# A spectral convolution: two images pass the threshold together in 512-wide instructions, and f1 and f6 hold one pair of images each

## The diff under test

Step 3 handles two images at one r in a round (`pair_3`: two neighbouring PSUM banks), so that each threshold instruction covers two banks with 512 columns; there are half as many of them, and still 512 rounds. A group n is now 4 tiles of 128 columns from both images (2 halves each). f1 and f6 hold one pair of images, 32 groups, in the room that held two images. Group n of the next pair is written into the places that step 2 (for f6: step 4) has just read, so the layout alternates from pair to pair: in odd pairs the 128 columns that a weight load reads in steps 2 and 4 lie 128 f16 elements apart (`f1_tiles`, `f6_tile`), in even pairs side by side. Odd pairs use a second copy of W with its columns permuted. Step 1 runs 33 groups ahead instead of 17, steps 4 and 5 33 and 34 behind instead of 18 and 19. Loads of x for step 1 are two DMAs of 256 KB instead of one of 512 KB. The lists of ScalarE, VectorE and GpSimd are reordered.

```diff
-    RPG = R // G
-    OB = C // CA
+    PAIR = 2 * G
     PO = P * C
     CPC = 2
...
-    AT_1, AT_2, AT_4, AT_5 = G + 1, 1, -(G + 2), -(G + 3)
-    AT_X_HI, AT_X_LO = AT_1 + 3, AT_1 + 2
-    TAIL = G + 6
+    AT_1, AT_2, AT_4, AT_5 = R + 1, 1, -(R + 1), -(R + 2)
+    AT_X_HI, AT_X_LO = AT_1 + 3, AT_1 + 3
+    TAIL = R + 5
     ALL = B * G
...
+    pairs_v = x.rearrange("(e b) (t cb ca) (a h) w -> e cb (ca a) (b t) (h w)", b=2, t=HALF, ca=CA, a=R)
...
-        f1hi = sb("f1hi", [L, 2, R, CB, CA], f16)
-        f1lo = sb("f1lo", [L, 2, R, CB, CA], f16)
-        f2hi = sb("f2hi", [L, 2, RPG, HALF, L], f16)
-        f2lo = sb("f2lo", [L, 2, RPG, HALF, L], f16)
-        over = sb("over", [L, FR, RPG, C], f32)
-        under = sb("under", [L, FR, RPG, C], f32)
-        f6 = sb("f6", [L, 2, RPG, C], f32)
-        f6hi = sb("f6hi", [L, 2, OB, R, CA], f16)
-        f6lo = sb("f6lo", [L, 2, OB, R, CA], f16)
+        f1hi = sb("f1hi", [L, R * BANK], f16)
+        f1lo = sb("f1lo", [L, R * BANK], f16)
+        f2hi = sb("f2hi", [L, 2, 2, HALF, L], f16)
+        f2lo = sb("f2lo", [L, 2, 2, HALF, L], f16)
+        over = sb("over", [L, FR, 2, C], f32)
+        under = sb("under", [L, FR, 2, C], f32)
+        f6 = sb("f6", [L, 2, BANK], f32)
+        f6hi = sb("f6hi", [L, R * BANK], f16)
+        f6lo = sb("f6lo", [L, R * BANK], f16)
...
-        wThi = sb("wThi", [L, HALF, PO], f16)
-        wTlo = sb("wTlo", [L, HALF, PO], f16)
...
-        S3 = (2, 3, 4, 5)
+        S3 = (2, 4)
...
+        def pair_3(m):
+            return ps[:, S3[m % 2]:S3[m % 2] + 2, :]
+        def f1_tiles(t, m):
+            if m // R % 2 == 0:
+                return t[:].rearrange("p (r t c) -> p r t c", r=R, t=TPB)[:, m % R, :, :]
+            return t[:].rearrange("p (c r t) -> p r t c", r=R, t=TPB)[:, m % R, :, :]
+        def f1_place(t, n):
+            if n // PAIR % 2 == 0:
+                return t[:].rearrange("p (r t g a) -> p r t g a", r=R, t=TPB, a=CA)[:, :, :, n % PAIR, :]
+            return t[:].rearrange("p (g a r t) -> p g a r t", r=R, t=TPB, a=CA)[:, n % PAIR, :, :, :]
+        def f1_source(n):
+            order = "j (t a r) -> j r t a" if n // PAIR % 2 == 0 else "j (t a r) -> j a r t"
+            return ps[:, bank_1(n), :].rearrange(order, t=TPB, r=R)
+        def f6_by_r(m):
+            return m // R % 2 == 1
+        def f6_place(t, m):
+            if f6_by_r(m):
+                return t[:].rearrange("p (r a b x) -> p r a b x", r=R, a=CA, b=2)[:, m % R, :, :, :]
+            return t[:].rearrange("p (x r a) -> p x r a", r=R, a=CA)[:, :, m % R, :]
+        def f6_source(m):
+            f6_m = f6[:, m % 2, :]
+            if f6_by_r(m):
+                return f6_m.rearrange("p (b a x) -> p a b x", a=CA, b=2)
+            return f6_m.rearrange("p (x a) -> p x a", a=CA)
+        def wT_part(t, half, p):
+            return t[:, 1, half, p * C:(p + 1) * C].rearrange("c (a x) -> c a x", a=CA)
+        def wT_source(half, p):
+            return ps[:, W_BANK + half, p * C:(p + 1) * C].rearrange("c (x a) -> c a x", a=CA)
+        def f6_tile(t, n, tile):
+            if f6_by_r(n):
+                return t[:].rearrange("p (r a g t) -> p g t (r a)", r=R, a=CA, t=TPB)[:, n % PAIR, tile, :]
+            return t[:].rearrange("p (g t r a) -> p g t (r a)", r=R, a=CA, t=TPB)[:, n % PAIR, tile, :]
...
-                b, k, q = chunk(n)
+                pair, g = divmod(n, PAIR)
+                slot = n // CPC % XS
                 wait_count(sp, xlo_ready, n + CPC - CPC * XS)
-                sp.dma_start(xin[:, k % XS, :, :], x_v[b, :, q, :]).then_inc(xin_in[k % XS], 16)
+                for c in range(CPC):
+                    sp.dma_start(xin[:, slot, c, :, :], pairs_v[pair, g + c]).then_inc(xin_in[slot], 16)
...
-            def step2(n):
-                b, g = divmod(n, G)
-                if g == 0:
-                    pe.wait_ge(f1lo_ready, n + G)
-                wait_count(pe, f2lo_ready, n)
+            def step2(m):
+                if m % R == 0:
+                    pe.wait_ge(f1lo_ready, m + PAIR)
+                wait_count(pe, f2lo_ready, m)
                 for t in range(TPB):
-                    r, half = g * RPG + t // HALF, t % HALF
                     for part in (f1hi, f1lo):
-                        mm = nc.tensor.matmul(
-                            ps[:, S2, t * L:(t + 1) * L],
-                            part[:, b % 2, r, half * CB // 2:(half + 1) * CB // 2, :].rearrange("p b a -> p (b a)"),
-                            h128h[:], start=(part is f1hi), stop=(part is f1lo))
+                        mm = nc.tensor.matmul(ps[:, S2, t * L:(t + 1) * L], f1_tiles(part, m)[:, t, :], h128h[:],
+                                              start=(part is f1hi), stop=(part is f1lo))
                 mm.then_inc(step2_done, 1)
-            def step3(n, k):
-                r = n * RPG + k
-                bank = ps[:, S3[r % 4], :]
-                wait_count(pe, low_ready, r - 3)
-                if k == 0:
-                    pe.wait_ge(f2lo_ready, n + 1)
+            def step3(m, image):
+                bank = pair_3(m)[:, image, :]
+                whi, wlo = wThi[:, int(f6_by_r(m)), :, :], wTlo[:, int(f6_by_r(m)), :, :]
+                if image == 0:
+                    wait_count(pe, low_ready, m - 1)
+                    pe.wait_ge(f2lo_ready, m + 1)
                 for half in range(HALF):
-                    nc.tensor.matmul(bank, f2hi[:, n % 2, k, half, :], wTlo[:, half, :], start=(half == 0), stop=False)
-                    nc.tensor.matmul(bank, f2hi[:, n % 2, k, half, :], wThi[:, half, :], start=False, stop=False)
+                    nc.tensor.matmul(bank, f2hi[:, m % 2, image, half, :], wlo[:, half, :],
+                                     start=(half == 0), stop=False)
+                    nc.tensor.matmul(bank, f2hi[:, m % 2, image, half, :], whi[:, half, :], start=False, stop=False)
                 for half in range(HALF):
-                    mm = nc.tensor.matmul(bank, f2lo[:, n % 2, k, half, :], wThi[:, half, :],
+                    mm = nc.tensor.matmul(bank, f2lo[:, m % 2, image, half, :], whi[:, half, :],
                                           start=False, stop=(half == HALF - 1))
-                mm.then_inc(step3_done, 1)
+                if image == 1:
+                    mm.then_inc(step3_done, 1)
             def step4(n):
-                b, g = divmod(n, G)
-                if g == 0:
-                    pe.wait_ge(f6lo_ready, n + G)
+                if n % PAIR == 0:
+                    pe.wait_ge(f6lo_ready, n + R)
                 wait_count(pe, f7lo_ready, n - 2 if n > DRAIN_4 else n)
                 for t in range(TPB):
                     for part in (f6hi, f6lo):
-                        mm = nc.tensor.matmul(ps[:, bank_4(n), t * L:(t + 1) * L],
-                                              part[:, b % 2, g * TPB + t, :, :].rearrange("i r o -> i (r o)"),
-                                              h128h[:], start=(part is f6hi), stop=(part is f6lo))
+                        mm = nc.tensor.matmul(ps[:, bank_4(n), t * L:(t + 1) * L], f6_tile(part, n, t), h128h[:],
+                                              start=(part is f6hi), stop=(part is f6lo))
                 mm.then_inc(step4_done, 1)
...
-            for n in range(CONSTS_AT, G):
+            nc.tensor.transpose(ps[:, VT_BANK, 0:L], vt_nat, ident).then_inc(vt_turned, 1)
+            for n in range(CONSTS_AT, R):
                 step1(n)
             pe.wait_ge(h_ready, 2)
             step2(0)
-            step1(G)
-            pe.wait_ge(wT_ready, 1)
+            step1(R)
+            pe.wait_ge(wT_ready, 1 + P * HALF)
             pe.wait_ge(vt_ready, 2)
...
             def f1_hi(n):
-                b, g = divmod(n, G)
                 act.wait_ge(step1_done, n + 1)
-                nc.scalar.copy(f1hi[:, b % 2, :, g * TPB:(g + 1) * TPB, :].rearrange("j r cb ca -> j r (cb ca)"),
-                               ps[:, bank_1(n), :].rearrange("j (q r) -> j r q", r=R)).then_inc(f1hi_ready, 1)
+                nc.scalar.copy(f1_place(f1hi, n), f1_source(n)).then_inc(f1hi_ready, 1)
...
-            def from_step3(n, k):
-                r = n * RPG + k
-                at = r % R
-                bank = ps[:, S3[r % 4], :]
-                if k == 0:
-                    wait_count(act, f6_ready, n + 1 - FR)
-                act.wait_ge(step3_done, r + 1)
-                nc.scalar.activation(bank[:, 0:C], bank[:, 0:C], ACT.Copy, scale=vt[:, 0, 0, at:at + 1])
-                nc.scalar.activation(over[:, n % FR, k, :], bank[:, C:2 * C], ACT.Relu,
-                                     scale=vt[:, 0, 1, at:at + 1], bias=neg_vt[:, 1, 1, at:at + 1])
-                nc.scalar.activation(under[:, n % FR, k, :], bank[:, C:2 * C], ACT.Relu,
-                                     scale=neg_vt[:, 0, 1, at:at + 1],
-                                     bias=neg_vt[:, 1, 1, at:at + 1]).then_inc(f4_ready, 1)
```

(193 more changed lines are left out.)

25 lines of the change are left out of this document (8 added, 17 removed).

## The computation

```python
def ref(x, v, W, T):      # x (32, 256, 64, 64) f32; v, T (2, 64, 64); W (2, 256, 256); H is the 64x64 Hadamard matrix
    f1 = jnp.einsum('bchw,wk->bchk', x, H)
    f2 = jnp.einsum('bchw,hk->bckw', f1, H)
    f3 = v[:, None, None, :, :] * f2[None]
    f4 = jnp.einsum('poc,pbchw->pbohw', W, f3)
    f5 = jnp.sign(f4) * jnp.maximum(jnp.abs(f4) - T[:, None, None, :, :], 0.0)
    f6 = f5.sum(axis=0)
    f7 = jnp.einsum('bchw,wk->bchk', f6, H) / n
    f8 = jnp.einsum('bchw,hk->bckw', f7, H) / n
    return f8 + x
```

## The kernel as it stood

| | before |
|---|---|
| median of 3 runs | 2503.91 us (2503.27 to 2505.43) |
| profiled execution: time, span | 2505.37 us, 2503.6 us |
| ACT busy | 2379.4 us (95%) |
| PE busy | 2345.0 us (94%) |
| DVE busy | 2173.8 us (87%) |
| POOL busy | 2080.1 us (83%) |
| chain that ended last | POOL 33%, PE 25%, ACT 17%, DVE 16%, issue 8% |

### One profiled run, no edit

How to read it: one execution, slowest core, us unless ns; L and a number is a source line. 1 busy time by engine, 2 the same in 40 slices (tenths; PEclk the granted TensorE clock), 3 DMA queues, 4 the chain that set the end, 5 groups by cost and what they waited for, 6 DMA issues and landing times.

```text
span 2503.6 us, 54169 instructions
## 1 busy us (share of the span) xinstructions
PE 2345.0 (94%) x19465; PEld 1396.3 (56%) x19465; DVE 2173.8 (87%) x4098; ACT 2379.4 (95%) x5127; POOL 2080.1 (83%) x2052
## 2 busy tenths in 40 slices
PE   6999999999999999999999999999999999999995
PEld 4455555555555555555555555555555555555553
DVE  5789888888888888888888888888888888888885
ACT  7999999999999999999999999999999999999983
POOL 6988888888888888888888888888888888888862
PEclk8999999999999999999999999999999999999998
DMA  5255555555555555555555555555555555555546
GB/s 140 77 168 158 173 166 164 176 157 175 165 165 175 158 175 163 167 173 158 176 162 168 171 159 177 160 169 170 160 177 159 171 168 161 177 158 173 144 118 176
DMA packets 800312, 407.01 MB, mean 163 GB/s; under 512 B 12464, under 2 KB 800048, under 8 KB 800048
## 3 DMA queue, kind: packets, MB, share of 16 engines
q1 hardware_dynamic: 800048, 403.56, 54.6%
HBM read 269.29 MB, written 134.22 MB: 161 GB/s over the span
## 4 chain that ended last, share of the span: by engine, by line
POOL 33%; PE 25%; ACT 17%; DVE 16%; issue 8%; DMA 0%; SPq 0%; ACTq 0%
POOL f L454 12%; POOL xlo L446 11%; POOL f6lo L471 10%; DVE f7lo L399 7%; PE ps L203 6%; ACT over L318 6%; ACT under L320 5%; DVE over L386 5%; PE ps L242 5%; PE ps L231 5%; PE ps L228 5%; PE ps L229 5%; ACT ps L317 4%; DVE over L393 4%; POOL f6hi L464 1%
## 5 line engine op out<-in xcount | busy, mean ns | idle before, releaser
L454 POOL TENSOR_TENSOR f<-over,under 128x512 f32<-128x512 f32 x512 | 652.1, 1274 | 368.7 <-DVE over L393 368.7
L228 PE MATMUL ps<-wTlo,f2hi 128*128 128x512 f16 x2048 | 776.6, 379 | 8.7 <-DVE f2lo L378 8.6
L229 PE MATMUL ps<-wThi,f2hi 128*128 128x512 f16 x2048 | 776.6, 379 | 0.0
L386 DVE SCALAR_TENSOR_TENSOR over<-ps,vt,over 128x256 f32<-128x256 f32 x1024 | 495.0, 483 | 279.6 <-ACT under L320 259.4
L231 PE MATMUL ps<-wThi,f2lo 128*128 128x512 f16 x2048 | 609.6, 379 | 0.0
L446 POOL TENSOR_TENSOR xlo<-xin,xhi 128x512 f16<-128x512 f32 x512 | 594.4, 1162 | 10.8 <-ACT xhi L295 10.8
L471 POOL TENSOR_TENSOR f6lo<-f,f6hi 128x512 f16<-128x512 f32 x512 | 594.4, 1161 | 0.1
L320 ACT ACTIVATE under<-ps,neg_vt 128x256 f32<-128x256 f32 x1024 | 583.2, 570 | 0.0
L318 ACT ACTIVATE over<-ps,neg_vt,vt 128x256 f32<-128x256 f32 x1024 | 576.3, 563 | 0.0
L317 ACT ACTIVATE ps<-ps,vt 128x256 f32<-128x256 f32 x1024 | 463.6, 453 | 73.9 <-PE ps L231 57.5
L393 DVE SCALAR_TENSOR_TENSOR over<-ps,neg_vt,over 128x256 f32<-128x256 f32 x1024 | 486.3, 475 | 0.7
(11 more groups left out here) (33 smaller groups left out, 3635.9 us busy)
## 6 DMA issues: line engine op xcount, KB each, us to landing
xin<-in_x_dram SPq DMA_DIRECT2D x256, 512.0 KB, 4.3
xy<-in_x_dram SPq DMA_DIRECT2D x256, 512.0 KB, 6.4
out_dram<-xy SPq DMA_DIRECT2D x256, 512.0 KB, 5.4
under<-in_W_dram SPq DMA_DIRECT2D x2, 256.0 KB, 3.0
h<-in_h_outer_dram SPq DMA_DIRECT2D x1, 64.0 KB, 1.7
ident<-in_eye_dram SPq DMA_DIRECT2D x1, 64.0 KB, 5.5
h<-in_h_inner_dram SPq DMA_DIRECT2D x1, 64.0 KB, 4.0
h32q<-in_h_outer_dram SPq DMA_DIRECT2D x4, 16.0 KB, 3.1
```

The lines of the kernel that those rows point to most:

```text
L228: nc.tensor.matmul(bank, f2hi[:, n % 2, k, half, :], wTlo[:, half, :], start=(half == 0), stop=False)
L229: nc.tensor.matmul(bank, f2hi[:, n % 2, k, half, :], wThi[:, half, :], start=False, stop=False)
L386: nc.vector.scalar_tensor_tensor(over[:, n % FR, k, :], ps[:, S3[r % 4], 0:C], vt[:, 1, 0, at:at + 1], over[:, n % FR, k, :], ALU.max, ALU ...
L454: nc.gpsimd.tensor_tensor(f6[:, n % 2, :, :].rearrange("i k o -> i (k o)"), over[:, n % FR, :, :].rearrange("i k o -> i (k o)"), under[:, ...
```

## On the chip

Slower: a run takes 10.9% more time than it did.

The changed kernel takes 2776.88 us (2774.58 to 2777.67), the kernel before 2503.92 us: a ratio of 1.109, 95% interval [1.107, 1.111], 10.9% slower. First, the page after: busy time by engine, and the chain of waits that ended last.

What follows compares the result with a forecast made beforehand. The prediction took TensorE to become the limit at 4.35 to 4.37 us a round. 512 rounds give 2232 us; plus 84 for the ends, plus 67 for deeper ends, less 11 for shorter rounds: 2372 us, range 2325 to 2480.

Steps and rivals of the forecast that it cites:

- ACT set the pace before: Steady rounds of the kernel before: ACT busy 4.61 of 4.73 us, GpSimd and TensorE waiting behind it.
- merging its threshold instructions relieves it: ACT's six 256-wide threshold instructions become three: 2.54 us a round become 1.81, so ACT needs about 3.9 us.
- The sum: Whole kernel: 2232 us of rounds, 84 of old ends, 67 more at the ends, less 11, make 2372 us.
- 67 us more at the ends: Fill and drain: pipeline 16 groups deeper at either end, 1.4 us a group in the fill, 2.8 in the drain.
- the term for GpSimd: GpSimd in each round: its work was to stay at 133.52 / 33 = 4.05 us.
- The failing step: TensorE in each round: its work was to stay at 4.73 less 0.38 us of waiting, 4.35 us.
- the strongest way to the other side: Odd pairs, weights 256 bytes apart: eight loads each 0.055 us longer, 4.8 us a round, about 2590 us; slower: 0.15.
- the 0.3 us of slack that the forecast left GpSimd: GpSimd in each round: 4.05 us of work beside a TensorE round of 4.35 to 4.37 us.
- The small loss: Start of step 4 in a pair: waits for the complete f6, once in 32 rounds, called smaller, no size given.

## Afterwards

### Why the prediction was wrong

The main cause of the slowdown: in each round, one of steps 2 and 4 loads its weights from addresses 256 bytes apart, and while those loads run (0.93 us instead of about 0.45) the instructions of ScalarE, VectorE and GpSimd beside them take about 0.8 us longer. With f1 and f6 read from contiguous blocks, and everything else as changed, the kernel took 2350.1 us instead of 2776.9. Point by point:

- That ACT set the pace before and that merging its threshold instructions relieves it: borne out. With contiguous loads, the wide `under` instruction takes 777 ns where two of 570 ns stood, ACT is busy for 4.10 us a round instead of 4.61 (3.9 was expected), and the kernel is 6.1% faster than before.
- The sum, 512 rounds of 4.35 to 4.37 us and 67 us more at the ends, 2372 us: close for a kernel without strided loads. That one ran rounds of about 4.37 us (1216 weight loads, 38 a round, in 140 us) and took 2350 us, 22 us less. In part that is luck, by the term for GpSimd (below).
- The failing step: the weight loads of steps 2 and 4 were put in the sum at their old cost, and at none for the other engines, though nothing in the trace before showed a strided one. The prediction named them as the strongest way to the other side, at 0.055 us each, 4.8 us a round and 2590 us, with a chance of 0.15 for slower.
- What that rival got right: TensorE. Eight strided loads cost it 0.93 - 0.45 = 0.48 us, 0.06 each, and its round in an odd pair was 4.86 to 4.89 us.
- What it missed: the loads are paid by all engines. "GpSimd keeps its work, 4.05 us a round" is the term that was mis-sized. Its four operations went from 4.21 to 5.03 us by their means and, back to back in an odd pair, to 5.17 us a round, so GpSimd, not TensorE, set the pace. Against the kernel with contiguous loads their sum is 0.833 us a round longer, 427 us in 512 rounds, and the measured difference is 427 us.
- That all of it counts has a second reason, in the same term. Even with contiguous loads GpSimd takes 4.36 to 4.37 us from round to round with practically no wait for another engine, as long as TensorE, and the chain that ended last is 70% GpSimd. Its instructions are as long as before, but the change reorders them. Before, the subtraction `f` (over - under) was followed by the `f6lo` (low part of the split) of the round before, which started 0.05 us before `f` ended. Now it is followed by the `f6hi` (high part) made from it, which starts 0.13 us after `f` has ended, and `f6lo` starts 0.08 us after `f6hi`. These idle times summed to 0.2 us on the page before and to 67.4 + 41.0 us on the page after, 0.21 us a round; with the lost overlap that is the 0.3 us between 4.05 and 4.36. So the 0.3 us of slack that the forecast left GpSimd was not there, with or without strided loads.
- The small loss "where f6 of a pair must be complete before step 4 begins" came out larger, as a consequence: GpSimd fell about 0.3 us a round behind TensorE, and TensorE waited 106.5 us in all at the 16 heads, up to 7.4 us each. With contiguous loads these waits summed to 14.8 us. The one looked at closely had TensorE's granted clock at 0.74 over 20 us, where it was 1.00 in the 40 us before.
- Strided loads as such are not enough: the changed kernel with the distance halved to 128 bytes took 2472.5 us, with GpSimd's `f` at 1273 ns, and the kernel before with 128 bytes throughout took 2513.8 us, 0.4% more than without.
- Neither depth nor handover is the cause: a kernel with f6 in blocks and f1 in rows of 272 instead of 256 bytes keeps both, regroups f1 as intended, and took 2354.9 us; at 256 bytes it took 2558.2 us (it also had a second copy of W, made once at the start).

What stays open is why loads 256 bytes apart hold up the other engines while loads 128 bytes apart do not, and whether other multiples of 256 bytes do the same. The order of GpSimd's list as before was not tried with contiguous loads. No kernel with f6 in padded rows was tried either, so no complete kernel that computes the reference's result was shown at 2355 us.

### What to carry to other kernels

When a change turns a contiguous operand of TensorE into a strided one, count the byte distance first and try rows with a few unused elements: here 8 of them, 272 bytes instead of 256, took away nearly all of the cost. A price for one engine is not enough: look in the timeline whether the instructions of other engines that overlap in time got longer, because the mean of a group only shows a mixture of normal and stalled ones. An engine's busy time a round is not the shortest round that it can run: when a list is reordered so that each instruction uses the result of the one before it, gaps come on top, here 0.3 us. And where the strongest rival rests on something that no row shows, it deserves a larger chance than a guess, here 0.15, gives it.

### What the runs showed of the hardware

- Duration of a weight load of 128 f16 columns by distance: 98 ns at 2 bytes, 113 at 8, 148 at 16, 149 at 32 and 64, 199 at 128, 261 at 256, but 146 at 272. Eight load and matmul pairs start over about 0.45 us up to 8 bytes, about 0.49 us at 16 to 64 and 272, 0.70 us at 128 and 0.93 us at 256.
- The Trainium skill (SBUF — State Buffer, Door 1: The DMA port swizzle) describes lines of 16 bytes that want two hits each. Up to 64 bytes the runs mostly agree: a load is a little longer at 8 bytes (113 ns for 98), but eight pairs take no longer, and from 16 bytes on they do. The further rises at 128 and 256 bytes (199 and 261 ns) and the 146 ns at 272 bytes show that more than the crossing of lines is at work.
- The Trainium skill (SBUF — State Buffer, Who interferes with whom) says that "PE and ACT never wait on anyone". Here ACT's `under` took 1576 ns beside loads 256 bytes apart and 780 ns beside loads 272 bytes apart, with the same operands. The measurement decides: beside loads of this pattern instructions of ScalarE, VectorE (`xy`: 1559 and 680 ns) and GpSimd (`f`: 1686 and 1270 ns) all take longer.
- GpSimd, two instructions of 128x512 in a row: the second starts about 0.05 us before the first has ended where it does not use its result (`f`, then `f6lo` of another group, before), and 0.13 us after where it does (`f`, then `f6hi`, with contiguous loads).
- TensorE's granted clock: 1.00 while it worked, 0.50 from 1210 to 1219 us in a stretch in which it stood from 1206.6 to 1214.0 us, with 128x512 matmuls of 0.64 us instead of 0.38.
